# Counting edges on one core: counts leave PSUM through ScalarE as two-byte tiles, and VectorE makes more of the one-hot rows

### What does this kernel compute?

```python
def rgcn_conv(h, src, dst, edge_type, w_rel, w_root, bias):
    xw = jnp.einsum('nd,rde->rne', h, w_rel)
    msg = xw[edge_type, src]
    count = jax.ops.segment_sum(jax.nn.one_hot(edge_type, NUM_REL), dst, num_segments=num_nodes)
    inv = jnp.where(count > 0, 1.0 / jnp.maximum(count, 1.0), 0.0)
    msg = msg * inv[dst, edge_type][:, None]
    agg = jax.ops.segment_sum(msg, dst, num_segments=num_nodes)
    return agg + h @ w_root + bias
...
h = jnp.concatenate([jnp.maximum(_layernorm(x), 0.0), node_emb[node_type]], axis=-1)
h = jax.nn.relu(rgcn_conv(h, ...))      # three times, 896, 768 and 768 columns out
return x + h
```

### What was edited?

ScalarE no longer makes one-hot rows. It copies each group's counts from PSUM to one of four two-byte tiles in SBUF, and VectorE adds the tile to the window. VectorE makes both wide rows of every slot and the second source row. A bank is free after the copy, a tile after the add. ScalarE's calls move: it follows the rounds being counted, where it made rows one round ahead.

```diff
-            def source_rows(it, between=None):
-                act.wait_ge(src_hot_b, it * RING + SRC_B_CREDIT)
-                for slot in range(RING):
-                    g = it * RING + slot
-                    nc.scalar.activation(src_squares[:, slot, :], iota_h[0:SUB, 0:P], ACT.Square, scale=-1.0,
-                                         bias=keys_t[:, 1, 1, bass.ds(g, 1)]).then_inc(src_squared, 1)
+            def evict_round(it, between=None):
                 for slot in range(RING):
                     g = it * RING + slot
                     if slot == RING - 1 and between is not None:
                         between()
-                    act.wait_ge(src_squared, g + 1)
-                    act.wait_ge(group_counted, g + RING_CREDIT - RING + 1)
-                    row = ring_main[0:SUB, slot, SUBS - 1, :]
-                    if slot in ACT_SLOTS:
-                        nc.scalar.activation(row, iota_h[0:SUB, :], ACT.Abs, scale=-1.0,
-                                             bias=keys_t[:, 0, SUBS - 1, bass.ds(g, 1)]).then_inc(col_far, 1)
-                    nc.scalar.activation(ring_src[0:SUB, slot, 1, :], src_squares[:, slot, :], ACT.Relu, scale=-1.0,
-                                         bias=one[0:SUB]).then_inc(src_hot_b, 1)
-                    if slot in ACT_SLOTS:
-                        act.wait_ge(col_far, len(ACT_SLOTS) * it + ACT_SLOTS.index(slot) + 1)
-                        nc.scalar.activation(row, row, ACT.Relu, scale=-1.0, bias=one[0:SUB]).then_inc(act_hot, 1)
+                    act.wait_ge(group_counted, g + RING_CREDIT + 1)
+                    act.wait_ge(group_added, g + TMP_CREDIT - TMP + 1)
+                    nc.scalar.activation(win_tmp[:, slot % TMP, :], trio[:, 1, slot % 2, 0:WIN_COLS],
+                                         ACT.Copy).then_inc(group_evicted, 1)
...
                         if b:
+                            for it in range(base, ROUNDS):
+                                evict_round(it)
                             high_h(0, b - 1, early_accs[b - 1])
                         for half in range(2):
+                            if b < EARLY - 1:
+                                evict_round(base + half)
                             split_w(0, b + 1, half, in_before(0, b) + scans(0) * SCAN_INC + (half + 1) * OWN_INC)
-                            if b < EARLY - 1:
-                                source_rows(ahead + half)
...
             def hot_rows(g, slot):
                 dve.wait_ge(group_counted, g + RING_CREDIT - RING + 1)
-                for u in range(SUBS - (slot in ACT_SLOTS)):
+                V.tensor_scalar(ring_src[0:SUB, slot, 1, :], iota_h[0:SUB, 0:P],
+                                keys_t[:, 1, 1, bass.ds(g, 1)], None, ALU.is_equal)
+                for u in range(SUBS):
...
-            def add_group(g, bank, first):
-                dve.wait_ge(group_counted, g + RING_CREDIT + 1)
-                dve.wait_ge(group_added, g + BANK_CREDIT)
-                add_window(bank, first).then_inc(group_added, 1)
+            def add_group(g, slot, first):
+                dve.wait_ge(group_evicted, g + BANK_CREDIT + 1)
+                dve.wait_ge(group_added, g + TMP_CREDIT)
+                add_window(win_tmp[:, slot % TMP, :], first).then_inc(group_added, 1)
...
-                    pe.wait_ge(src_hot_b, g + 1 + SRC_B_CREDIT)
-                    if slot in ACT_SLOTS:
-                        pe.wait_ge(act_hot, len(ACT_SLOTS) * it + ACT_SLOTS.index(slot) + 1)
-                    pe.wait_ge(group_added, g + BANK_CREDIT - 1)
+                    pe.wait_ge(group_evicted, g + BANK_CREDIT - 1)
```

More of the change, by code:

```diff
@@ L68 @@
 RING = 4
-ACT_SLOTS = (3,)
+TMP = 4
 FAR_STEPS = 7
@@ L122 @@
 SRC_CREDIT = 1
-SRC_B_CREDIT = 1
+TMP_CREDIT = TMP
 SCAN_INC = 2 * 16
@@ L280, in gnn_kernel @@
         assert used + 21 <= RELS * N
-        src_squares = part[0:SUB, 0:RING * P // 2].bitcast(F16).rearrange("p (s c) -> p s c", s=RING)
+        win_tmp = h_b[:].rearrange("p a k n -> p (a k n)")[
+            :, 2 * N + NODE_TILES * RELS * P:2 * N + NODE_TILES * RELS * P + TMP * WIN_COLS].rearrange("p (s c) -> p s c", s=TMP)
         resid = flat_b[:, 0:2 * NODE_TILES * P].rearrange("p (s j c) -> p s j c", s=2, j=NODE_TILES)
@@ L294, in gnn_kernel @@
         main_hot, src_hot, ring_keyed = sem("main_hot"), sem("src_hot"), sem("ring_keyed")
-        src_squared, src_hot_b = sem("src_squared"), sem("src_hot_b")
-        col_far, act_hot = sem("col_far"), sem("act_hot")
-        group_counted, group_added = sem("group_counted"), sem("group_added")
+        group_counted, group_evicted, group_added = sem("group_counted"), sem("group_evicted"), sem("group_added")
         far_hot, far_counted, far_added = sem("far_hot"), sem("far_counted"), sem("far_added")
@@ L503, in source_rows @@
                         between()
-                    act.wait_ge(src_squared, g + 1)
-                    act.wait_ge(group_counted, g + RING_CREDIT - RING + 1)
-                    row = ring_main[0:SUB, slot, SUBS - 1, :]
-                    if slot in ACT_SLOTS:
-                        nc.scalar.activation(row, iota_h[0:SUB, :], ACT.Abs, scale=-1.0,
-                                             bias=keys_t[:, 0, SUBS - 1, bass.ds(g, 1)]).then_inc(col_far, 1)
-                    nc.scalar.activation(ring_src[0:SUB, slot, 1, :], src_squares[:, slot, :], ACT.Relu, scale=-1.0,
-                                         bias=one[0:SUB]).then_inc(src_hot_b, 1)
-                    if slot in ACT_SLOTS:
-                        act.wait_ge(col_far, len(ACT_SLOTS) * it + ACT_SLOTS.index(slot) + 1)
-                        nc.scalar.activation(row, row, ACT.Relu, scale=-1.0, bias=one[0:SUB]).then_inc(act_hot, 1)
+                    act.wait_ge(group_counted, g + RING_CREDIT + 1)
+                    act.wait_ge(group_added, g + TMP_CREDIT - TMP + 1)
+                    nc.scalar.activation(win_tmp[:, slot % TMP, :], trio[:, 1, slot % 2, 0:WIN_COLS],
+                                         ACT.Copy).then_inc(group_evicted, 1)
             act.wait_ge(scales_ready, w_scaled_at(0))
             split_w(0, 0, 0, OWN_INC)
-            for n in range(ROUNDS_FIRST):
-                source_rows(n)
+            evict_round(0)
+            evict_round(1)
             split_w(0, 0, 1, IN0)
-            source_rows(ROUNDS_FIRST)
+            evict_round(2)
             def store(t):
@@ L592, in _ @@
                     for b in range(EARLY):
-                        ahead = ROUNDS_FIRST + b * EARLY_ROUNDS + 1
+                        base = ROUNDS_FIRST + b * EARLY_ROUNDS
                         high_embeddings(b)
@@ L597, in _ @@
                             for bank in range(2):
-                                source_rows(ahead + 2 * jj + bank, lambda: high_message(
+                                evict_round(base + 2 * jj + bank, lambda: high_message(
                                     0, b, 2 * jj + bank, bank, P, early_msgs[b]))
                         for j in range(NODE_TILES - 2, NODE_TILES):
-                            source_rows(ahead + j, lambda: high_message(
+                            evict_round(base + j, lambda: high_message(
                                 0, b, j, j % 2, P if j < NODE_TILES - 1 else LAST_ROWS, early_msgs[b]))
[L603 to L606, removed]
+                        base += NODE_TILES
+                        with act.Fori(base, base + K_TILES[0]) as it:
+                            evict_round(it)
+                        base += K_TILES[0]
                         take_root(0, b, early_accs[b], 0)
                         if b:
+                            for it in range(base, ROUNDS):
+                                evict_round(it)
                             high_h(0, b - 1, early_accs[b - 1])
                         for half in range(2):
+                            if b < EARLY - 1:
+                                evict_round(base + half)
                             split_w(0, b + 1, half, in_before(0, b) + scans(0) * SCAN_INC + (half + 1) * OWN_INC)
-                            if b < EARLY - 1:
-                                source_rows(ahead + half)
                     high_h(0, EARLY - 1, early_accs[EARLY - 1])
@@ L774, in hot_rows, with add_window @@
                 ins.then_inc(main_hot, 1)
-            def add_window(bank, first):
+            def add_window(window, first):
                 view = counts[:, :, :, bass.ds(first, WIN)]
-                return V.tensor_tensor(view, view, trio[:, 1, bank, 0:WIN_COLS].rearrange(
+                return V.tensor_tensor(view, view, window.rearrange(
                     "p (j r d) -> p j r d", j=NODE_TILES, r=RELS), ALU.add)
@@ L869, in count_rounds @@
                         g = (it + n) * RING + slot
-                        add_group(g, slot % 2, firsts[n * RING + slot])
+                        add_group(g, slot, firsts[n * RING + slot])
```

(12 more changed lines are left out.)

### Where does the old version spend its time?

How to read it: one execution, slowest core, us unless ns; L and a number is a source line. 1 busy time by engine, 2 the same in 40 slices (tenths; PEclk the granted TensorE clock), 3 DMA queues, 4 the chain that set the end, 5 groups by cost and what they waited for, 6 DMA issues and landing times.

```text
span 1676.1 us, 28579 instructions
## 1 busy us (share of the span) xinstructions
PE 1537.2 (92%) x8768; PEld 862.3 (51%) x8768; DVE 780.6 (47%) x1326; ACT 399.1 (24%) x737; POOL 191.4 (11%) x421
## 2 busy tenths in 40 slices
PE   1139878899999999999999999999999999999997
PEld 1114334455555555555555556565555655556564
DVE  7978979773334242444333342424333242423323
ACT  1467878111111212120211111120201112111110
POOL 3636858100000000000000000000000000000000
PEclk9759989999999999999999999999999999999998
DMA  5421010010202111020202021111201010120100
GB/s 192 172 92 38 26 57 26 1 37 21 63 19 63 44 38 59 23 66 16 82 19 63 19 63 44 38 44 37 72 26 53 16 53 28 40 68 1 43 15 15
DMA packets 96250, 79.07 MB, mean 47 GB/s; under 512 B 4194, under 2 KB 84720, under 8 KB 96216
## 3 DMA queue, kind: packets, MB, share of 16 engines
q1 hardware_dynamic: 88536, 74.80, 14.4%
q10 hardware_dynamic: 7680, 3.84, 0.8%
HBM read 74.79 MB, written 3.84 MB: 47 GB/s over the span
## 4 chain that ended last, share of the span: by engine, by line
PE 81%; POOL 9%; issue 6%; DVE 3%; POOLq 0%; DMA 0%; DVEq 0%; SPq 0%; ACT 0%
PE trio L1189 36%; PE pair L1134 33%; PE trio L1153 10%; POOL inv L445 5%; POOL inv L444 1%; POOL counts L429 1%; DVE h_a L691 1%; POOL h_b L322 1%; DVE part L720 1%; POOL inv L438 1%; DVE inv L950 0%; PE trio L1231 0%; PE trio L1314 0%; POOL inv L436 0%; PE pair L1180 0%
## 5 line engine op out<-in xcount | busy, mean ns | idle before, releaser
L1189 PE MATMUL trio<-counts,msg 128*128 (+2 forms) x3240 | 579.4, 339 | 0.5 <-DVE inv L946 0.5
L1189 PEld LDWEIGHTS trio<-counts,msg 128*128 (+2 forms) x3240 | 314.5, 97 | 262.0 <-issue 1.8
L1134 PE MATMUL pair<-w_split,h_a 128*128 128x384 f16 (+1 forms) x2340 | 401.1, 327 | 0.0
L856 DVE SCALAR_TENSOR_TENSOR msg<-pair,sc,msg 128x384 f16<-128x384 f32 (+2 forms) x180 | 111.1, 617 | 430.4 <-ACT msg L545 428.6
L1134 PEld LDWEIGHTS pair<-w_split,h_a 128*128 (+2 forms) x2340 | 231.0, 101 | 149.6 <-issue 10.8
L545 ACT ACTIVATE msg<-pair,sc 128x384 f16<-128x384 f32 (+2 forms) x180 | 104.4, 580 | 622.0 <-PE pair L1134 622.0
L959 DVE SCALAR_TENSOR_TENSOR part<-trio,sc,inv 128x417 f32<-128x417 f32 x171 | 111.5, 652 | 302.6 <-PE trio L1189 298.6
L1134 PE MATMUL pair<-w_split,h_b 128*128 128x384 f16 (+1 forms) x1260 | 205.7, 326 | 0.0
L1134 PEld LDWEIGHTS pair<-w_split,h_b 128*128 (+2 forms) x1260 | 126.6, 100 | 78.5
L1153 PE MATMUL trio<-h_a,w_split 128*128 128x417 f16 (+2 forms) x702 | 132.7, 340 | 0.0
L842 DVE SCALAR_TENSOR_TENSOR w_split<-w_raw,sc,w_split 128x2048 f16<-128x2048 f32 (+2 forms) x38 | 76.0, 2000 | 96.9 <-ACT w_split L486 95.1
(11 more groups left out here) (142 smaller groups left out, 791.8 us busy)
## 6 DMA issues: line engine op xcount, KB each, us to landing
w_raw<-in_L_gnn_w_rel_dram SPq DMA_DIRECT2D x39, 384.0 KB, 3.2
w_raw<-in_L_gnn_w_rel_dram SPq DMA_DIRECT2D x57, 256.0 KB, 3.3
w_raw<-in_L_gnn_w_rel_dram SPq DMA_DIRECT2D x39, 192.0 KB, 2.7
msg<-in_L_gnn_w_rel_dram SPq DMA_DIRECT2D x12, 448.0 KB, 5.2
w_raw<-in_L_gnn_w_root_dram SPq DMA_DIRECT2D x13, 384.0 KB, 3.7
w_raw<-in_L_gnn_w_root_dram SPq DMA_DIRECT2D x19, 256.0 KB, 4.6
w_split<-in_L_gnn_w_rel_dram SPq DMA_DIRECT2D x9, 448.0 KB, 5.5
h_b<-in_x_dram SPq DMA_DIRECT2D x6, 576.0 KB
```

The costliest lines, as they stand in the source:

```text
L856: V.scalar_tensor_tensor(out=lo, in0=pair[0:rows, bank, 0:RELS * P], scalar=c_(l, M_SCALE)[0:rows], in1=hi, op0=ALU.mult, op1=ALU.subtract ...
L1134: last = M.matmul(pair[0:rows, bank, 0:RELS * P], stationary, moving, start=(i == 0), stop=(i == len(passes) - 1))
L1189: last = M.matmul(trio[:, slot, c, 0:cw], msgs[pm][0:rows, bass.ds(j, 1), r * P:(r + 1) * P].rearrange("p j e -> p (j e)"), counts[0:rows, ...
```

### How long did it take before?

| what | before |
|---|---|
| median of three runs | 1680.83 us |
| profiled execution | span 1676.1 us |
| busy over the span | PE 1537.2 us, DVE 780.6, ACT 399.1, POOL 191.4 |
| busy in 250 to 300 us | PE 43.38 us, DVE 46.78, ACT 43.58, POOL 41.63 |
| adds to `counts` | 160, the first at 110.7 us, the last at 302.4 us |

### Faster or slower?

About level: a run takes 0.43% more time than it did.

The changed kernel takes 1687.86 us, the median of four runs (1686.28 to 1688.09), beside 1680.84 us for the kernel before: a ratio of 1.0043, 95% interval 1.0029 to 1.0056. It is slower, by about 7 us.

A forecast was written before the change was run, and what follows sets the result against it. VectorE was taken to bound the edge-group counts, GpSimd close behind: a round grows from 3.34 to 3.64 us, 12 us over 40 rounds, half taken as hidden, leaving 6 us and 1687 us, range 1670 to 1704 us.

The forecast's parts named there:

- The sum for VectorE: Counting rounds: four adds, eight wide and four narrow rows make 3.64 us instead of 3.34, 12 us over 40 rounds.
- halved for those with messages: In the 20 message rounds TensorE and its waits hide part of VectorE's 12 us; half is taken, 6 us.
- GpSimd was said to be close behind VectorE and to keep its work: Edge-group counts: GpSimd needs 656 ns per first source row, 2.62 us a round, plus guards and copies, unchanged.
- The added hand-off: Counts: the added step from count to eviction to add should hide behind the ring of four, costing nothing.
- Its rival: Adds fall to a wide row's 0.225 us: round 3.18 us, 0.16 less, about 1674 us; faster by over 0.2%: 0.31.

### Why the time was right and half of its mechanism was not

**Main cause.** The change costs about 7 us (1680.84 to 1687.86 us) because VectorE's new work in SBUF, the adds from two-byte tiles and the second source rows (narrow rows, 128 columns), lengthens the source rows that GpSimd makes in the same stretch, from 656 to 799 ns each, and the counts wait for them. With GpSimd's later rows left out of both kernels these take the same time, 1678.88 us before and 1679.22 us changed, so the loss needs GpSimd's rows. They cost 2.5 us of the counting rounds in the kernel before and 9.8 us in the changed one (by the medians of whole runs about 1 and about 8 us).

**The sum for VectorE: near in size, but not the loss.** The prediction gave VectorE 0.34 us an add, 0.12 us a narrow row and 0.225 us a wide one (360 columns), 0.30 us more a round of four groups. Of the 40 rounds 14 are root rounds (seven for each of two blocks, in which TensorE does root passes between the counts) and 20 are message rounds. In the root rounds of the changed kernel the medians from start to start are 0.29 us for the add, 0.16 us for the narrow row and 0.255 us for a wide one (0.51 for two); the kernel before has 0.44 us for the add and the same 0.51 us for two wide rows. That makes 3.84 us a round (four adds, eight wide rows, four narrow ones) against 3.55 us (four adds, seven wide rows), 0.29 us more: the terms were each off, the narrow row too low and the add too high, and their errors cancel. Without GpSimd's rows the 14 root rounds are 3.5 us longer after the change, 0.25 us each, though part of that compares a round in which ScalarE came last with one in which VectorE did. But the sum was applied to all 40 rounds and halved for those with messages, and there the sign is other: without GpSimd's rows the 20 message rounds are 2.4 us shorter after the change, for a reason that no run shows (parts of single traces, so a weak number). Over all rounds gains and costs nearly cancel, and VectorE's longer list by itself is not the 7 us.

**The step that failed: GpSimd was said to be close behind VectorE and to keep its work.** It kept its instructions, not their length: its row went from 656 to 799 ns. Nor was it behind. The waits, 100 to 320 us (what waits, for what, total us, times, longest us), show who came last for the counts. The kernel before:

```profile
PEld trio L1091 <- POOL inv L445: 47.8, 41, 14.2
POOL inv L444 <- PE trio L1091: 34.7, 35, 7.3
...
PE trio L1091 <- POOL inv L445: 25.9, 16, 13.8
...
PE trio L1091 <- DVE counts L778: 13.2, 26, 1.2
...
PEld trio L1091 <- DVE inv L772: 6.4, 9, 0.9
```

The changed kernel:

```profile
PEld trio L1078 <- POOL inv L443: 56.9, 50, 14.6
PE trio L1078 <- POOL inv L443: 33.6, 23, 14.2
...
POOL inv L442 <- PE trio L1078: 15.7, 18, 5.6
...
PEld trio L1078 <- DVE inv L759: 12.2, 17, 2.0
...
PE trio L1078 <- DVE inv L759: 6.4, 7, 1.7
```

Besides the first row of all (the waits of about 14 us), TensorE and its weight loads (PEld) wait longer for GpSimd's rows than for VectorE's wide rows, in both kernels; without that first row the weight loads' wait for GpSimd grew from 33.6 to 42.3 us. GpSimd's own waiting for a free slot fell from 34.7 to 15.7 us. In the root rounds it had no such wait even before the change, so it had no slack there, and a sum over VectorE's list was a sum over an engine that mostly did not come last. With a quarter of GpSimd's rows given to ScalarE, and VectorE's list left as it was, the kernel took 1682.2 us, and GpSimd waited 42.7 us.

**That VectorE's work in SBUF stretches GpSimd's rows is shown by two runs.** With the narrow rows reading PSUM instead of SBUF GpSimd's row fell from 799 to 702 ns; with the adds reading PSUM, and ScalarE's eviction gone with them, it fell to 669 ns; in neither run was GpSimd edited. That the eviction was the cause is unlikely: with half of the narrow rows moved to ScalarE, which then does more, the row fell to 751 ns. The effect is more than the sum of two parts: beside the eight wide rows of a round, the SBUF adds without SBUF narrow rows cost GpSimd's row 46 ns over its old 656 ns and the narrow rows without SBUF adds 13 ns, but both together 143 ns. In the other direction, two wide rows take 0.51 us from start to start in the changed kernel and 0.45 us with GpSimd's rows left out (medians of the 14 root rounds). But this was there before the change, 0.51 and 0.44 us, so it is no part of the loss. The Trainium skill, page "SBUF — State Buffer", section "Who interferes with whom", says that VectorE and GpSimd share a pair of ports, and that `tensor_scalar` in its fast two-port modes and any VectorE operation with two SBUF inputs can hold it against a GpSimd operation that reads SBUF, while one with at most one SBUF input outside those modes does not. These runs agree with it: 799 ns falls to 702 or 669 ns when one of the operations takes an input from PSUM.

**Why PSUM operands were no cure.** They freed GpSimd and lengthened VectorE, which was nearly as close to the limit: 1692.05 us with the narrow rows from PSUM, 1702.5 us with the adds from PSUM. So two engines stood side by side at the limit, and freeing one at the other's expense lost. It also means that no run gave GpSimd its old 656 ns back and left VectorE as fast as it was: that the longer rows are how the 7 us are lost follows from the runs without these rows and from the waits for them, and was not measured by itself.

**The added hand-off was rightly left out of the sum.** With GpSimd's rows left out the step from count through eviction to add is there, and the time is that of the kernel before with the same omission. VectorE's idle time ahead of its adds did not grow either, 17.3 us before and 16.0 us after. (Without the step the kernel was slower, 1702.5 us, but with slower adds.)

**What the right time owes to luck.** The prediction took half of a VectorE sum of 12 us for 40 rounds; the 7 us came from another place, so that the forecast of 1687 us came so near is luck. Its rival, adds as cheap as a wide row for 1674 us, failed in size: the shortest add took 0.25 us from start to start, the median one 0.29 us. What stays open is the message rounds: GpSimd's rows cost them 4.4 us after the change and 0.4 us before, although the weight loads waited only 3.1 us there for those rows.

### What carries over to other kernels?

When work moves on VectorE from PSUM to SBUF, look at GpSimd's rows in the same stretch before counting the saving: here an engine whose instructions stayed became slower by 143 ns a row, and as it was at the limit, its new length was the cost. The row to check is the mean time of the neighbour's instruction. The dearer operand is no remedy by itself: reading PSUM gave GpSimd its time back and the kernel lost more on VectorE. Where two engines are close to each other, sum a change by stage and for both engines, and ask of each stage which one arrives last.

### What did the runs show of the hardware that was not expected?

- The same GpSimd instruction, 128 two-byte columns, took 0.60 us with VectorE's row list done and 0.80 us (799 ns) on average beside it, although GpSimd's own code was unchanged.
- A narrow `tensor_scalar` of 128 two-byte columns from SBUF costs VectorE 0.16 us from start to start (254 ns recorded), a wide one of 360 columns 0.23 to 0.255 us: nearly three times the columns for about half as much again.
- The two-byte adds into a 12-column window took from 326 to 530 ns, most of them near 0.34, 0.42 or 0.47 us. GpSimd is not the reason: without its rows they took from 330 to 510 ns, and the edge groups with the short adds (under 0.38 us) were the same for 152 of 160. So it is something of the group; what it is, its window's start for one, was not tried.
